# Attention by delays with a gated feed-forward layer: the low parts of early weights moved behind the selects, and the first two rows reordered

## The diff under test

In the units without expert work the low parts (`stage_lo`) of part 0 move on VectorE from before `choose_delays` to behind it, and those of part 1 move into the next unit, ahead of the product `we`. ScalarE's high parts (`stage_hi`) of part 0 move in those units from before the copies of ze and zo to behind the split of the next context. In units 0 to 3 the correlation and the exponentials lie in a bank of their own (bank 1, not used there so early), so KE and Q of the next unit wait only for the copies of the earlier KE and for the readers of the earlier Q. The residual of row 0 is loaded with the first weights, not in iteration 1; the constants' loads are reordered, and TensorE's first product waits for one of their three pieces.

```diff
--- before.py
+++ after.py
@@ -179,7 +179,8 @@
         P_Q = bank[6]
         P_OUT = (bank[0], bank[2])
         P_KE = P_CORR = bank[7]
-        P_EXP = P_Q
+        P_FIRST = bank[1]
+        FIRST_UNITS = 4
         SCORES = GROUPS[2][1] - GROUPS[2][0] - EXPERTS
         P_SCORE = P_H[2][:, SCORES:SCORES + EXPERTS]
         P_GEXP = P_H[2][:, SCORES + EXPERTS:SCORES + 2 * EXPERTS]
@@ -254,6 +255,16 @@
         wt_mm, q_mm, ke_mm, t_mm, we_mm, wo_mm, corr_mm, ko_mm, out_mm, h_mm, y_mm = (
             sem(n) for n in ("wt_mm", "q_mm", "ke_mm", "t_mm", "we_mm", "wo_mm", "corr_mm", "ko_mm", "out_mm",
                              "h_mm", "y_mm"))
+
+        def first(u):
+
+            return isinstance(u, int) and u < FIRST_UNITS
+
+        def corr_bank(u):
+            return P_FIRST if first(u) else P_CORR
+
+        def exp_bank(u):
+            return P_FIRST if first(u) else P_Q
 
         def after(eng, s, n):
 
@@ -308,13 +319,19 @@
 
             sp.dma_start(xa[:, :], row_of(x, 0)).then_inc(x_in, 16)
             load_c(0, 0)
-            for n, dst in enumerate(const_stage):
-                sp.dma_start(dst, split_c[:, n * CH:(n + 1) * CH]).then_inc(split_in[n], 16)
+
+            def load_split(n):
+                sp.dma_start(const_stage[n], split_c[:, n * CH:(n + 1) * CH]).then_inc(split_in[n], 16)
+
+            load_split(0)
+            sp.dma_start(sign[:, :], sign_c).then_inc(const_in, 16)
             sp.dma_start(plain[:, :, :], plain_c.rearrange("p (n l) -> p n l", l=L)).then_inc(const_in, 16)
-            sp.dma_start(sign[:, :], sign_c).then_inc(const_in, 16)
             load_c(0, 1)
+            load_split(1)
+            load_split(2)
             for n in range(len(stage)):
                 stage_in(n)
+            sp.dma_start(res[:, 0, :], row_of(x, 0)).then_inc(res_in[0], 16)
             stage_in_after(range(JOBS_AT[0]))
 
             def body(m, k, att, back, ffn, more):
@@ -325,7 +342,7 @@
                     next_row, last_row, done_row = sp.snap(i + 1), sp.snap(i - 1), sp.snap(i - 2)
                 for s in range(2):
                     u = 2 * i + s
-                    if s == 0 and back:
+                    if s == 0 and back and not (isinstance(m, int) and i == 1):
                         after(sp, result, 2 * i - 4)
                         sp.dma_start(res[:, 1 - k, :], row_of(x, last_row)).then_inc(res_in[1 - k], 16)
                     if more:
@@ -386,18 +403,26 @@
                 last.then_inc(y_mm, 1)
 
             pe.wait_ge(const_in, 32)
-            pe.wait_ge(split_ready, len(const_stage))
+            pe.wait_ge(split_ready, 1)
 
             def start_unit(u):
 
                 pe.wait_ge(c_hi, u + 1)
                 pe.wait_ge(c_lo, u + 1)
-                after(pe, marked8, u)
-                after(pe, w_exp, u)
+                if isinstance(u, int) and u <= FIRST_UNITS:
+                    after(pe, ke_r_out, u)
+                    after(pe, ke_i_out, u)
+                else:
+                    after(pe, marked8, u)
+                    after(pe, w_exp, u)
                 three(P_KE[:, :], const("even_fwd_v"), pair(c_op), True, True).then_inc(ke_mm, 1)
                 pe.wait_ge(q_hi, u + 1)
                 pe.wait_ge(q_lo, u + 1)
-                after(pe, top_step, 5 * u - 1)
+                if isinstance(u, int) and u <= FIRST_UNITS:
+                    after(pe, q_swapped, u)
+                    after(pe, zc, u)
+                else:
+                    after(pe, top_step, 5 * u - 1)
                 three(P_Q[:, :], const("even_fwd"), pair(q_op), True, True).then_inc(q_mm, 1)
 
             start_unit(0)
@@ -407,10 +432,14 @@
                 pe.wait_ge(zc, u + 1)
                 pe.wait_ge(ke_r_out, u + 1)
                 pe.wait_ge(ke_i_out, u + 1)
+                if first(u):
+                    after(pe, top_step, 5 * u - 1)
                 for t in range(NT):
-                    last = nc.tensor.matmul(P_CORR[:, t * L:(t + 1) * L], zf[:, t * L:(t + 1) * L], corr_inv,
+                    last = nc.tensor.matmul(corr_bank(u)[:, t * L:(t + 1) * L], zf[:, t * L:(t + 1) * L], corr_inv,
                                             start=True, stop=True)
                 last.then_inc(corr_mm, 1)
+                if isinstance(u, int) and u == 0:
+                    pe.wait_ge(split_ready, len(const_stage))
                 three(P_KO[:, :], const("odd_fwd_v"), pair(c_op), True, True).then_inc(ko_mm, 1)
 
             def body(m, k, att, back, ffn, more):
@@ -569,8 +598,9 @@
                         swapped(wo_s, P_WO).then_inc(wo_swapped, 1)
                     if att and (s == 0 or more):
                         split_q_hi(u + 1, 1 - s, i + s)
-                    for n in jobs_of(m, i, s, 0):
-                        stage_hi(n)
+                    if ffn:
+                        for n in jobs_of(m, i, s, 0):
+                            stage_hi(n)
                     if ffn and s == 0:
                         act.wait_ge(gate_step, 6 * j + 1)
                         nc.scalar.mul(g_neg[:, :], g8a[:, 0:1], -1.0).then_inc(gate_negated, 1)
@@ -585,13 +615,16 @@
                         copy(zo_op[0][:, :], wo[:, :]).then_inc(zo_hi, 1)
                     if att and (s == 0 or more):
                         split_c_hi(u + 1, 1 - s, i + s)
+                    if not ffn:
+                        for n in jobs_of(m, i, s, 0):
+                            stage_hi(n)
                     if att:
                         act.wait_ge(top_step, 5 * u + 1)
                         nc.scalar.mul(neg_max[:, :], top8[:, :, 0], -1.0).then_inc(max_negated, 1)
                         act.wait_ge(max_negated, u + 1)
                         act.wait_ge(marked8, u + 1)
                         for t in range(NT):
-                            last = nc.scalar.activation(P_EXP[:, t * L:(t + 1) * L], P_CORR[:, t * L:(t + 1) * L],
+                            last = nc.scalar.activation(exp_bank(u)[:, t * L:(t + 1) * L], corr_bank(u)[:, t * L:(t + 1) * L],
                                                         ACT.Exp, bias=neg_max[:, t:t + 1])
                         last.then_inc(w_exp, 1)
                     if s == 1 and back:
@@ -700,7 +733,7 @@
                 alone(dve, step, row + 1)
                 nc.vector.bn_aggr(mv[:, n, :], stats[:, n, :, :]).then_inc(done, 1)
 
-            def choose_delays(u, corr_):
+            def choose_delays(u, corr_, exp_):
 
                 alone(dve, corr_mm, u + 1)
                 for t in range(NT):
@@ -721,7 +754,7 @@
                 dve.wait_ge(top_step, 5 * u + 3)
                 dve.wait_ge(w_exp, u + 1)
                 for t in range(NT):
-                    last = stt(w[:, t, :], rest[:, t, :], TAKEN, P_EXP[:, t * L:(t + 1) * L], ALU.is_equal, ALU.mult,
+                    last = stt(w[:, t, :], rest[:, t, :], TAKEN, exp_[:, t * L:(t + 1) * L], ALU.is_equal, ALU.mult,
                                accum_out=w_sum[:, t:t + 1])
                 last.then_inc(top_step, 1)
                 dve.wait_ge(top_step, 5 * u + 4)
@@ -813,6 +846,9 @@
                         dve.wait_ge(res_in[1 - k], 16 * (m + k))
                         half = res[:, 1 - k, s * CH:(s + 1) * CH]
                         tt(half, half, P_OUT[s][:, :], ALU.add).then_inc(x2, 1)
+                    if isinstance(m, int) and 0 < u <= FIRST_UNITS:
+                        for n in jobs_of((u - 1) // 4, (u - 1) // 2, (u - 1) % 2, 1):
+                            stage_lo(n)
                     if prev:
                         after(dve, ze_lo, v)
                         dve.wait_ge(we_swapped, v + 1)
@@ -826,8 +862,9 @@
                         dve.wait_ge(wo_swapped, v + 1)
                         dve.wait_ge(ko_out, v + 1)
                         tt(wo[:, :], P_WO[:, :], ko_r[:, :], ALU.mult).then_inc(o_real, 1)
-                    for n in jobs_of(m, i, s, 0):
-                        stage_lo(n)
+                    if ffn:
+                        for n in jobs_of(m, i, s, 0):
+                            stage_lo(n)
                     if s == 1 and back:
 
                         dve.wait_ge(x2, 2 * i)
@@ -839,14 +876,18 @@
                     if ffn and s == 0:
                         gate_h(1, j)
                     if att:
-                        choose_delays(u, P_CORR)
+                        choose_delays(u, corr_bank(u), exp_bank(u))
                     if ffn and s == 0:
                         gate_h(0, j)
                     if ffn and s == 1:
                         add_up(0, j, k)
                         add_up(1, j, k)
-                    for n in jobs_of(m, i, s, 1):
-                        stage_lo(n)
+                    if not ffn:
+                        for n in jobs_of(m, i, s, 0):
+                            stage_lo(n)
+                    else:
+                        for n in jobs_of(m, i, s, 1):
+                            stage_lo(n)
 
```

## The program it belongs to

```python
qf = jnp.fft.fft(q, axis=2); kf = jnp.fft.fft(k, axis=2)
corr = jnp.fft.ifft(qf * jnp.conj(kf), axis=2).real
topk = int(C * np.log(L))                       # 9
w, idx = jax.lax.top_k(corr.transpose(0, 1, 3, 2), topk)
w = jax.nn.softmax(w, axis=-1)
for i in range(topk):
    g = jnp.minimum(idx[:, :, None, :, i] + pos, L - 1)
    out = out + w[:, :, None, :, i] * jnp.take_along_axis(v, g, axis=2)
...
scores = xf @ Wr.T
top_vals, top_idx = jax.lax.top_k(scores, 16)
G = zeros.at[rows, top_idx].set(softmax(top_vals))
h = jnp.einsum('nd,krd->nkr', xf, A)
out = jnp.einsum('nkr,kdr->nd', h * G[:, :, None], B)
...
x = x + xattn(layernorm(x), ctx, ctx)
x = x + 2.0 * ffn(layernorm(x), A, B, Wr)
```

## Where the time went without the edit

| | before |
|---|---|
| median of 3 runs | 1289.72 us (1288.62 to 1290.75) |
| the profiled execution | 1290.0 us, span 1288.2 us |
| busy in the span: TensorE, VectorE, ScalarE, GpSimd | 95%, 77%, 77%, 63% |
| mean granted clock of TensorE | 0.988 |
| chain that ended last: TensorE, VectorE, ScalarE | 89%, 4%, 3% |

### One profiled run, no edit

How to read it: one execution, slowest core, us unless ns; L and a number is a source line. 1 busy time by engine, 2 the same in 40 slices (tenths; PEclk the granted TensorE clock), 3 DMA queues, 4 the chain that set the end, 5 groups by cost and what they waited for, 6 DMA issues and landing times.

```text
span 1288.2 us, 24300 instructions
## 1 busy us (share of the span) xinstructions
PE 1222.2 (95%) x6464; PEld 1031.1 (80%) x6464; DVE 993.5 (77%) x3396; ACT 987.9 (77%) x1858; POOL 807.1 (63%) x774
## 2 busy tenths in 40 slices
PE   3449999999999999999999999999999999999997
PEld 2337788888888888888888888888888888888886
DVE  6788877888787788878778887877888787787732
ACT  6878788877878887787888788878878887887720
POOL 2656576676667667666766766676676667666620
PEclk9969999999999999999999999999999999999999
DMA  6321221201111111111111111111111111111010
GB/s 210 104 91 58 66 67 42 66 30 59 65 65 65 41 65 33 56 65 65 65 41 65 37 53 65 65 65 41 65 39 51 65 65 65 41 65 48 11 33 33
DMA packets 29438, 77.04 MB, mean 60 GB/s; under 512 B 4320, under 2 KB 4448, under 8 KB 29408
## 3 DMA queue, kind: packets, MB, share of 16 engines
q1 hardware_dynamic: 29408, 76.69, 17.7%
HBM read 59.90 MB, written 16.78 MB: 60 GB/s over the span
## 4 chain that ended last, share of the span: by engine, by line
PE 89%; DVE 4%; ACT 3%; DMA 1%; issue 1%; SPq 0%; POOL 0%; DVEq 0%; ACTq 0%; POOLq 0%
PE bank L352 27%; PE bank L354 26%; PE bank L353 26%; PE bank L362 4%; PE bank L411 4%; PE bank L430 2%; DVE bt_lo L771 1%; DVE aw_lo L771 1%; DMA res<-a_t 1%; DVE rest L711 0%; DMA res<-x 0%; ACT wo_s L496 0%; ACT qs L496 0%; ACT bank L594 0%; ACT bt_hi L496 0%
## 5 line engine op out<-in xcount | busy, mean ns | idle before, releaser
L352 PE MATMUL bank<-aw_hi,t_hi 128*128 128x288 f32 (+1 forms) x768 | 252.5, 329 | 1.1 <-DVE t_lo L802 1.1
L354 PE MATMUL bank<-aw_hi,t_lo 128*128 128x288 f32 (+1 forms) x768 | 252.7, 329 | 0.0
L353 PE MATMUL bank<-aw_lo,t_hi 128*128 128x288 f32 (+1 forms) x768 | 252.4, 329 | 0.0
L661 POOL TENSOR_TENSOR qs<-qs,ke_i 128x512 f32<-128x512 f32 x64 | 82.6, 1291 | 258.8 <-ACT ke_i L561 258.8
L352 PE MATMUL bank<-bt_hi,t_hi 128*128 128x512 f32 x512 | 202.6, 396 | 1.4 <-DVE t_lo L802 1.1
L353 PE MATMUL bank<-bt_lo,t_hi 128*128 128x512 f32 x512 | 202.5, 395 | 0.0
L354 PE MATMUL bank<-bt_hi,t_lo 128*128 128x512 f32 x512 | 202.4, 395 | 0.0
L352 PEld LDWEIGHTS bank<-aw_hi,t_hi 128*128 128x128 f32 x768 | 144.7, 188 | 14.1 <-issue 1.3
L353 PEld LDWEIGHTS bank<-aw_lo,t_hi 128*128 128x128 f32 x768 | 144.8, 188 | 12.9
L354 PEld LDWEIGHTS bank<-aw_hi,t_lo 128*128 128x128 f32 x768 | 144.8, 188 | 11.5
L496 ACT ACTIVATE ke_r<-bank 64x512 f32<-64x512 f32 x128 | 75.6, 590 | 57.5 <-PE bank L354 56.6
(11 more groups left out here) (113 smaller groups left out, 3481.7 us busy)
## 6 DMA issues: line engine op xcount, KB each, us to landing
xa<-x SPq DMA_DIRECT2D x32, 512.0 KB, 3.3
c<-ctx SPq DMA_DIRECT2D x64, 256.0 KB, 3.5
res<-x SPq DMA_DIRECT2D x32, 512.0 KB, 3.8
out<-y SPq DMA_DIRECT2D x32, 512.0 KB, 2.9
y<-b_t SPq DMA_DIRECT2D x10, 256.0 KB, 3.1
res<-a_t SPq DMA_DIRECT2D x6, 256.0 KB, 4.1
y<-a_t SPq DMA_DIRECT2D x5, 256.0 KB, 3.1
act_in<-a_t SPq DMA_DIRECT2D x5, 256.0 KB, 4.2
```

The source lines that it names most:

```text
L352: nc.tensor.matmul(dst, st[0], mv_[0], start=start, stop=False)
L353: nc.tensor.matmul(dst, st[0], mv_[1], start=False, stop=False)
L354: return nc.tensor.matmul(dst, st[1], mv_[0], start=False, stop=stop)
L661: tt(qs[:, :], qs[:, :], ke_i[:, s, :], ALU.mult).then_inc(q_terms, 1)
```

## Timing with the edit

Run time went up by 0.65%.

| | before | after |
|---|---|---|
| median | 1289.17 us (4 runs, 1288.04 to 1290.75) | 1297.01 us (4 runs, 1296.75 to 1298.23) |
| ratio after to before, 95% interval | | 1.0065, 1.0053 to 1.0077 |
| span of the profiled execution | 1288.2 us | 1294.9 us |
| first matmul of the experts (`aw_hi,t_hi`) | 100.00 us | 107.95 us |
| busy: VectorE, ScalarE, GpSimd | 993.5, 987.9, 807.1 us | 989.5, 988.4, 807.2 us |

The kernel became 0.65% slower, 7.8 us. The work is the same, and the loss lies ahead of the experts. The page's slices of after, which answer to the earlier trace rows: the second digit of TensorE is 4 as before, the first fell from 3 to 2, the third rose from 4 to 5 and the fourth fell from 9 to 8; from the fifth on both kernels show 9 in every slice but the last.

The account below looks back on a forecast made before the run. It took the VectorE-ScalarE loop of some 22 us per unit, before TensorE's gapless stretch, to set the time. 9 + 3 - 6 = 6 us slower gave 1296 us, range 1283 to 1304.

Parts of the forecast that it names:

- 9 us for reloads: First three units, end of exponentials to ke_r: 7 us instead of 4 us, three times 3 us, 9 us slower.
- 3 us for the norm of row 0: Row 0's normalization, begun at 91.2 us as the exponentials ended, waits for early low parts behind the select: about 3 us more.
- 6 us of gain: Low parts and the residual's arrival no longer delay selects: 2 us gained in each of three units, part being spent again.
- The step that failed: Between exponentials and ke_r: weights (about 2 us), one low part (0.7), the load (4.2) and its copy, 7 us.
- The price of the high parts between the context's split and the exponentials: First batch of high parts now lies ahead of the exponentials and spends part of the gain; no separate size given.
- the wait of 3.17 us for the residual: The residual's arrival held VectorE for 3.17 us; its removal was counted within the gain of 2 us per unit.
- KE and Q early: KE and Q earlier give little, since ke_r started when ScalarE had finished other work.
- The remainder: After the first two rows TensorE is busy without a gap, so a fixed time follows the start of that stretch.

## Looking back

### Why the prediction was right, and where its terms were off

The forecast was 1296 us, as a sum: 9 us for reloads, 3 us for the norm of row 0, less 6 us of gain. The measured time was 1297.01 us. The direction and the mechanism were right. That the figure came so near is partly luck: the traces give 6.3 us, 4.0 us and 2.1 us for the three terms, so two of them were too large by 2.7 and 3.9 us and cancelled in part.

**The main cause is a buffer that comes free too late.** In each of the first three units ScalarE's last one or two high parts come from a staging buffer that had held a job of the same unit, and that job's low part now stood behind the whole select: the load started only when the exponentials, the weights and a low part were done. ScalarE waited 5.81 us for such loads, and the three stretches from the end of the exponentials to ScalarE's next copy of KE (ke_r) grew from 12.58 to 18.84 us, 6.3 us. The norm of row 0 added 4.0 us, and shorter stretches elsewhere gave 2.1 us back. With only the four jobs concerned put back ahead of the select, and all else left as changed, these stretches were 12.56 us and the kernel took 1288.47 us instead of 1297.01 us; some 2.3 us of that difference lay in the stretches up to the exponentials, which had fewer high parts ahead of them. With the new order of high and low parts (and the residual loaded early) as the only change, the kernel took 1297.81 us; with that order undone and all else kept, 1288.68 us against 1288.83 us of the kernel before.

**The size of the reload term.** The three waits for a load behind a select were put at 9 us and cost 6.3 us. The step that failed took each load at 4.2 us, the median of the loads into one buffer tile in the kernel before. There, those from 20 us on took 4.1 to 4.2 us, and at 19.9 to 22.3 us, for example, five transfers were started. In the chain of waits of the kernel after, the loads took 3.29, 2.62 and 2.48 us from issue to landing. That fewer transfers run beside them is the likely reason, and not shown by a run. The Trainium skill, "DMA: Bandwidth & Descriptors", section "Anatomy of one DMA — SWDGE (gpsimd) path", gives a fixed 2.0 us and a share by size for transfers that GpSimd issues; an estimate from it for 256 KB is 2.6 us, which the trace's 2.5 to 3.3 us roughly bear out, though here SyncE issues them.

**The size of the gain.** Selects that no longer wait for low parts were to gain 2 us in each of three units, 6 us; the four stretches from ke_r to the end of the exponentials gained 2.1 us in sum, from 65.40 to 63.32 us. Units 1 to 3 gained 3.3 us and unit 0 lost 1.3 us. The price of the high parts between the context's split and the exponentials was named in the forecast, but set too low: unit 0's exponentials ended 13.37 us after its first copy of KE instead of 12.11 us, and those of unit 1 began 2.0 us after VectorE had marked the first eight delays. And the wait of 3.17 us for the residual was no gain: in the kernel with the old order but the residual loaded early, the stretch of unit 2, where it had been, went from 18.44 us to 18.21 us only, as other waits took its place.

**The norm of row 0.** It was put at 3 us, and the stretch from unit 3's exponentials to the next ke_r grew by 4.0 us, from 3.46 to 7.50 us. With the two low parts before it put back the kernel took 1294.91 us, 2.1 us less than the changed one and not 4.0, since these then delay the select again.

**KE and Q early, and the own bank.** The forecast gave them little, and they gave nothing that could be measured: with them kept and the old order of the parts KE was multiplied 2.5 us before the exponentials instead of after them, but its copies wait for ScalarE, not for TensorE, and the kernel took 1288.68 us against 1288.83 us.

**The remainder.** It was taken as fixed, and it was nearly so: from the first matmul of the experts to the end of the span it took 1188.2 us before and 1187.0 us after.

### What to carry to other kernels

When work is moved behind a long step, look at what its end releases, and above all at buffers: a piece whose buffer is loaded again for the same stage belongs ahead of the long step, even if the others gain by moving. With six buffers, a unit that splits seven or eight pieces has one or two such pieces. And a wait that the profile shows (3.17 us for a residual) is a gain only if nothing else ends as late: follow the path without that wait before counting it.

### What the runs showed of the hardware

A subtraction of VectorE with both inputs in SBUF (128x512) took 0.68 us alone and 1.75 us while GpSimd worked, and GpSimd's products took 1.71 us instead of 1.27 us at the same time, so that both pay. VectorE's products with one input in PSUM stayed at 0.68 us beside a working GpSimd. The Trainium skill, "SBUF — State Buffer", section "SBUF: two separate sides", says that the two share a pair of ports, and that an operation of VectorE with two SBUF inputs needs it against one of GpSimd that reads SBUF; the trace agrees, with 1.75 us against 0.68 us.

The granted clock of a window need not tell how fast the matmuls in it were. From 20 to 60 us the profile granted TensorE 0.99 before and 0.69 after, but the 512-column matmuls on the weights followed each other by 0.43 us in both kernels at about the same place (34.05 to 34.47 us before, 36.48 to 36.91 us after), the pace of 1.2 GHz by 512 columns in 0.43 us. In the same window of before, some matmuls of that width followed each other by 0.24 us (52.87 to 53.11 us). The kernel with the new bank and the old order of the parts, 0.68 in that window, took 1288.68 us against 1288.83 us before.
